# The last eight patch pairs as a group of six and a group of two, each engine with its own list of closing steps

## The diff under test

The last group of 8 pairs becomes a group of 6 pairs (96 rows, scanned in five batches) and a group of 2 pairs (32 rows), called final. The final group has code of its own (`f_...`): it works in buffers lent from the ring slot that pair 29 has left, and in the banks of PSUM that the pairs used; it spreads its step sizes over the state lanes with a selecting product of 32-bit numbers in place of three bf16 parts, and multiplies the decay rates in on VectorE; it scans in two batches, and its output product is collected in four quarters of a bank that one more product joins. From pair 30 on, each engine follows a written list of steps of its own. The last two pairs keep the order that the pairs before them have, and are interleaved with the chain of the group of 6; the unread products are gone. The order of loads from memory is not edited.

```diff
@@ -41,14 +41,16 @@
 SR = ROWS_E + OWN
 
 
-GROUP_PAIRS = (8, 8, 8, 8)
+GROUP_PAIRS = (8, 8, 8, 6)
+FINAL_PAIRS = 2
 CLASS_AT = 4
 SECOND_HALF = (0, 1, 1)
 HIGH_COPIES = ((0, 0), (0, 1), (1, 0), (1, 1), (0, 2), (1, 2)), ((0, 0), (0, 1), (1, 0), (0, 2), (1, 1), (1, 2))
 SCAN_LAG = 2
 OUTPUT_LAG = 1
-SCAN_TILES = BANK // (max(GROUP_PAIRS) * 2 * OWN)
-assert set(GROUP_PAIRS) == {8} and sum(GROUP_PAIRS) == NPAIR and max(GROUP_PAIRS) * 2 * OWN <= 128 and not any(n % 2 for n in GROUP_PAIRS)
...
@@ -59,7 +61,7 @@
         self.last = first_pair + pairs - 1
         self.T = 2 * pairs if pairs else 1
         self.M = self.T * OWN
-        starts = [0, 3, 7, 11, 15, 19, 22, NT]
+        starts = [0, 5, 10, 15, 20, NT] if self.M == 96 else [0, 3, 7, 11, 15, 19, 22, NT]
         self.batches = list(zip(starts, starts[1:]))
         self.nb = len(self.batches)
         self.b0 = batches_before
...
@@ -70,17 +72,23 @@
 
 def make_groups():
     groups, pair, token, batches = [], 0, 0, 0
-    for i, pairs in enumerate((0,) + GROUP_PAIRS):
+    for i, pairs in enumerate((0,) + GROUP_PAIRS + (FINAL_PAIRS,)):
         g = Group(i, pair, pairs, token, batches)
         groups.append(g)
         pair, token, batches = pair + pairs, token + g.T, batches + g.nb
-    return groups
-
-
-GROUPS = make_groups()
-GROUP_OF = {n: g for g in GROUPS for n in range(g.p0, g.p0 + g.np)}
+    return groups[:-1], groups[-1]
+
+
+GROUPS, FINAL = make_groups()
+GROUP_OF = {n: g for g in GROUPS + [FINAL] for n in range(g.p0, g.p0 + g.np)}
 TMAX = max(g.T for g in GROUPS)
 MMAX = TMAX * OWN
+FT, FM = FINAL.T, FINAL.M
+F_STAT = (FINAL.g, FINAL.g + 1, FINAL.g + 1)
+FTILES = NT // 2
+FBATCHES = ((0, FTILES // 2), (FTILES // 2, FTILES))
+assert FM == QUAD
+CHUNK = 2
 
 
 def group_hooks(g):
...
@@ -100,34 +108,55 @@
                 ("output", i - SCAN_LAG - OUTPUT_LAG)]
         hooks.append([(name, j) for name, j in step if 0 <= j < g.nb])
         hooks[-1] += second.get(i, [])
-        hooks += 0 * wait if g is not GROUPS[-1] else []
     hooks += [["quantise"]] + 2 * wait + [["quant_turn"], ["ffn", "finish"], ["store"]]
     return [[(s if isinstance(s, tuple) else (s, 0)) + (g,) for s in hook] for hook in hooks]
 
 
-def last_steps(g):
-
-    names = ("center unread1 attn_turn unread1 project unread5 soften step_bias token_turn unread1 step_size "
-             "softplus0 copy_bc0 spread0 stack0 softplus1 stack_rest0 split0 decay0 spread1 copy_bc1 decay1 "
-             "split1 scan0 spread2 stack1 read0 decay2 stack_rest1 spread3 output0 scan1 decay3 scan2 spread4 "
-             "spread5 output1 read1 output2 decay4 spread6 output3 scan3 read2 read3 decay5 scan4 output4 "
-             "decay6 read4 scan5 output5 read5 scan6 output6 unread4 read6 quantise quant_turn ffn finish "
-             "store")
-    parts = [(name.rstrip("0123456789"), name) for name in names.split()]
-    return [(step, int(name[len(step):] or 0), g) for step, name in parts]
+CLOSING = {
+    "PE": ("mix28 place29 kq30.0 kq30.1 v29.0 v29.1 v29.2 mix29 step_bias attn_turn project kq30.2 f_open f_own0 f_own1 "
+           "token_turn turn30 step_half0 bc_half0 kq31.0 score30 step_half1 spread0 kq31.1 bc_half1 v30.0 place30 "
+           "f_own2 spread1 v30.1 v30.2 spread2 turn31 v31.0 score31 v31.1 out0 spread3 place31 mix30 out1 v31.2 spread4 "
+           "mix31 out2 f_attn_turn f_project out3 out4 out5 out6 f_step_bias f_token_turn out7 out8 out9 f_step_size "
+           "out10 out11 f_bc f_spread0 quant_turn f_spread1 f_join_bias ffn f_output0 f_output1 f_output2 f_output3 "
+           "f_join f_quant_turn f_ffn "),
+    "ACT": ("place29 copy_v29 attn_turn center project soft_exp soft_deviation copy_kq30 token_turn softplus0 stack0 "
+           "softplus1 copy_bc0 stack_rest0 score30 place30 copy_bc1 decay0 stack1 copy_kq31 stack_rest1 f_copy_own "
+           "copy_v30 decay1 score31 decay2 place31 copy_v31 f_center f_attn_turn f_attn_deviation decay3 decay4 "
+           "f_soften f_soft_deviation f_token_turn f_softplus quantise f_copy_bc f_decay0 quant_turn f_decay1 "
+           "f_quantise f_quant_turn store f_store "),
+    "DVE": ("center logits soft_stats soft_rows turn30 resid step_half0 parts step_half1 decay0 score30 decay1 scan0 "
+           "read0 turn31 decay2 score31 scan1 read1 scan2 decay3 decay4 f_center read2 f_logits scan3 f_soften "
+           "f_normalise read3 scan4 f_resid read4 product_stats f_delta quantise_rows f_drop0 f_input0 f_scan0 f_drop1 "
+           "f_read0 f_input1 f_scan1 f_read1 f_part f_product_stats finish f_quantise_rows f_finish "),
+    "POOL": ("keep_own30 carry keep_own31 split_second f_tables f_carry "),
+}
+
+
+def closing_steps(engine):
+
+    last = GROUPS[-1]
+    steps = []
+    for name in CLOSING[engine].split():
+        step, _, part = name.partition(".")
+        word = step.rstrip("0123456789")
+        number = step[len(word):]
+        if word in ("kq", "v", "place", "turn", "score", "mix", "copy_kq", "copy_v", "keep_own"):
+            steps.append((word, int(part or 0), int(number)))
+        else:
+            steps.append((word, int(number or 0), FINAL if word.startswith("f_") else last))
+    return steps
 
 
 def schedule():
 
     order, waiting = [("fold", 0, None)], []
     ends = {g.last: g for g in GROUPS if g.np}
-    final = NPAIR - 1
 
     def hook():
         if waiting:
             order.extend(waiting.pop(0))
 
-    for n in range(final):
+    for n in range(FINAL.p0):
         if n == CLASS_AT:
             waiting += group_hooks(GROUPS[0])
         for part in range(3):
...
@@ -156,33 +185,8 @@
                 order.append(("mix", 0, n - 1))
                 waiting += group_hooks(ends[n - 1])
             hook()
-
-    last = ends[final]
-    order.append(("kq", 0, final))
-    hook()
-    order.append(("place", 0, final - 1))
-    order.append(("kq", 1, final))
-    order.append(("copy_kq", 0, final))
-    order.append(("mix", 0, final - 2))
-    hook()
-    order.append(("v", 0, final - 1))
-    order.append(("turn", 0, final))
-    hook()
-    order.append(("v", 1, final - 1))
-    order.append(("score", 0, final))
-    hook()
-    order.append(("v", 2, final - 1))
-    order.append(("copy_v", 0, final - 1))
-    order.append(("v", 0, final))
-    order.append(("place", 0, final))
-    order.append(("v", 1, final))
-    order.append(("v", 2, final))
-    order.append(("copy_v", 0, final))
-    order.append(("mix", 0, final - 1))
-    order.append(("mix", 0, final))
     for steps in waiting:
         order += steps
-    order += last_steps(last)
     return order
 
...
@@ -299,6 +303,26 @@
 
         mean_of = attn[0:DH, 0:DH]
 
+
+        LENT = (GROUPS[-1].last % RING) * 3 * PIECE
+        lent_cols = [LENT]
+
+        def lent(columns, rows=128):
+            at = lent_cols[0]
+            lent_cols[0] += columns
+            assert lent_cols[0] <= LENT + 3 * PIECE
+            return ring[0:rows, at:at + columns]
+
+        f_sel = lent(FTILES * 128, DH)
+        f_a, f_db = (lent(NT * OWN * (FT + 1)) for _ in range(2))
+        f_y = lent(NT * FM)
+        f_attn, f_e, f_xs, f_own, f_resid, f_bv, f_h1b, f_xn, f_o = (lent(D, FM) for _ in range(9))
+        f_part = lent(D)
+        f_bc = lent(2 * FM)
+        f_delta, f_dexp, f_xsT, f_attnT = (lent(2 * FM, DH) for _ in range(4))
+        f_neglam = lent(NT)
+        f_st6, f_mv, f_ve, f_rstd, f_z, f_eps = (lent(n, FM) for n in (18, 6, 3, 3, 3, 2))
+
         bv_rows, by_token = rows[0:TMAX, :, :], to_rows[0:TMAX, :]
         rows2, ones2 = rows[QUAD:QUAD + 2, 0, :], to_rows[QUAD:QUAD + 2, :]
...
@@ -326,6 +350,8 @@
         ps_o = psum("ps_o")
         ps_w = [psum(f"ps_w{i}") for i in range(3)]
         STEP_BANKS, BC_BANKS, REP_BANKS = (ps_w[1], ps_o), (ps_w[2], ps_w[0]), (ps_w[1], ps_w[2], ps_w[0])
+        F_STEP, F_TURN, F_ROWS = ps_kq, ps_att, ps_v
+        F_REP = (ps_att, ps_v)
         OWN_COLS = slice(BANK - D, BANK)
         SCORE = slice(3 * 128, 3 * 128 + NB)
...
+
+        def f_tiles(t, i):
+
+            t0, t1 = FBATCHES[i]
+            w = OWN * (FT + 1)
+            return t[:, 2 * t0 * w:2 * t1 * w].rearrange("p (j t) -> p j t", t=FT + 1)[:, :, 1:]
 
         small = [
             (p128[:, :], a["p128"]), (p96[:, :], a["p96"]), (rows1, a["rows1"]), (rows2, a["rows2"]),
...
@@ -599,20 +638,21 @@
                         last.wait_op(weighed, n + 1, "sem-ge")
                 last.then_inc(placed_ps, 1)
 
-            def own(g):
+            def own(g, chunks=range(KT)):
 
                 pe.wait_ge(fold_copied, 4 * KT)
                 pe.wait_ge(x_kept, g.last + 1)
-                for k in range(KT):
+                for k in chunks:
                     last = mm(ps_mix[0:g.M, OWN_COLS], xown[:, g.g % 2, k, 0:g.M], pf[:, k, :], False, False)
-                last.then_inc(own_ps, 1)
+                if chunks[-1] == KT - 1:
+                    last.then_inc(own_ps, 1)
 
             def mix(n):
 
```

(265 more changed lines are left out.)

229 lines of the change are left out of this document (191 added, 38 removed).

## The computation

```python
flat = patches(x)                                        # (64, 64, 768)
q, k, v = (einsum('bnf,nfd->bnd', flat, W) + b for W, b in ((Wq, bq), (Wk, bk), (Wv, bv)))   # weights differ by patch n
scores = einsum('bnd,cnd->nbc', q, k) / sqrt(192)        # attention over the images, patch by patch
attn = einsum('nbc,cnd->bnd', softmax(scores), v)
att = layernorm(attn) * ln_g + ln_b + flat @ p1_w + p1_b
h = softmax(((((att @ w0 + b0) @ w1 + b1) @ w2 + b2) @ w3 + b3) @ w4 + b4 + att @ p2_w + p2_b)
h = concat([cls_tok, h], axis=1)                         # 65 tokens
xs = layernorm(h)
delta = softplus(xs @ Wd.T + bd);  Bt, Ct = xs @ WB.T, xs @ WC.T
# state (192 x 16) per image, run over the 65 tokens in order
state[t] = exp(-delta[t] * lam) * state[t-1] + delta[t] * Bt[t];   y[t] = state[t] * Ct[t]
h = h + y.reshape(..., 192 * 16) @ Wout.T + bout
xq = int8(clip(round(layernorm(h) / 0.02)))
return h + (xq @ weight_t) * 2e-4 + bias
```

## Baseline

| what | value |
|---|---|
| time, median of 3 runs | 466.01 us (465.44 to 467.05) |
| span of the profiled execution, slowest core | 462.2 us |
| span of the other cores | 458.0 to 461.8 us |
| TensorE busy | 391.0 us (85%) |
| VectorE busy | 135.4 us (29%) |
| ScalarE busy | 122.7 us (27%) |
| moved from memory | 137.58 MB |

### Profiler output for the unedited kernel

The page is one execution under the profiler, slowest core; times in us unless marked ns, Lnnn a source line. Parts: engine busy times, 40 slices in busy tenths (PEclk is TensorE's granted clock), DMA queues, the critical chain, the costliest instruction groups (busy, mean ns, idle before and its releaser), DMA issues.

```text
span 462.2 us, 11303 instructions; the slowest of 8 cores (458.0 to 462.2 us)
## 1 busy us (share of the span) xinstructions
PE 391.0 (85%) x4556; PEld 291.9 (63%) x4556; DVE 135.4 (29%) x391; ACT 122.7 (27%) x445; POOL 29.0 (6%) x84
## 2 busy tenths in 40 slices
PE   0999989889976898998668889996889899979875
PEld 0999876565644566776445667764556577656674
DVE  4000110123220348520001477300014592101494
ACT  1021021116220256121002473211113732111561
POOL 0000000001000001100010020000100200100030
PEclk9999999989997999999879999999789999999858
DMA  7999999999999999999999999999999999992000
GB/s 198 346 296 359 327 341 324 346 330 344 330 334 336 336 329 341 337 334 335 331 339 337 338 324 336 338 332 335 341 328 341 344 329 337 332 330 82 1 1 9
DMA packets 23229, 138.72 MB, mean 300 GB/s; under 512 B 2805, under 2 KB 3530, under 8 KB 14602
## 3 DMA queue, kind: packets, MB, share of 16 engines
q1 hardware_dynamic: 22224, 137.09, 88.8%
q10 hardware_dynamic: 954, 0.89, 0.7%
HBM read 137.58 MB, written 0.40 MB: 299 GB/s over the span
## 4 chain that ended last, share of the span: by engine, by line
PE 42%; DMA 42%; DVE 6%; ACT 3%; issue 3%; POOL 2%; SPq 1%; ACTq 0%; POOLq 0%
DMA ring<-in_wkq 40%; PE ps_w L449 15%; PE ps_kq L449 11%; PE ps_o L449 8%; PE ps_v L449 3%; DMA ring<-in_w3t 2%; PE ps_mix L449 2%; DVE work L1112 2%; PE ps_att L449 2%; ACT d_stack L887 1%; PE ps_att L579 1%; SPq L434 1%; DVE work L1104 1%; DVE work L1122 1%; POOL d_part L1207 1%
## 5 line engine op out<-in xcount | busy, mean ns | idle before, releaser
L449 PE MATMUL ps_kq<-ring,xring 128*8 128x96 f32 (+1 forms) x2328 | 126.0, 294 | 36.4 <-DMA ring<-in_wkq 36.1
L449 PEld LDWEIGHTS ps_kq<-ring,xring 128*8 128x8 f32 (+1 forms) x2328 | 93.5, 112 | 56.2 <-issue 48.7
L449 PE MATMUL ps_v<-ring,xring 128*64 128x192 f32 x744 | 81.6, 341 | 1.1 <-DMA ring<-in_wv 1.1
L1017 DVE TENSOR_TENSOR kT_sb<-ps_att,p 96x256 f32<-96x256 f32 x32 | 13.5, 421 | 171.3 <-PE ps_att L579 171.3
L449 PEld LDWEIGHTS ps_v<-ring,xring 128*64 128x64 f32 x744 | 45.5, 137 | 22.7 <-issue 16.0
L449 PE MATMUL ps_o<-wout,work 128*128 128x192 f32 (+1 forms) x240 | 43.0, 345 | 0.9 <-DVE work L1122 0.5
L896 ACT ACTIVATE work<-ps_w,neglam 128x128 f32<-128x128 f32 (+1 forms) x120 | 32.4, 349 | 23.7 <-DVE work L1104 23.4
L449 PEld LDWEIGHTS ps_o<-wout,work 128*128 128x128 f32 (+1 forms) x240 | 33.9, 178 | 3.6 <-DVE work L1122 1.9
L1112 DVE TENSOR_TENSOR_SCAN work<-work 128x544 f32<-128x544 f32 (+5 forms) x35 | 33.4, 955 | 1.1 <-ACT work L896 1.0
L825 ACT ACTIVATE probT<-ps_att 128x16 f32<-128x16 f32 x32 | 5.9, 183 | 100.2 <-PE ps_att L449 100.1
L814 ACT ACTIVATE prob<-ps_att,smax 40x64 f32<-40x64 f32 x32 | 9.9, 309 | 80.7 <-DVE smax L1028 80.5
(11 more groups left out here) (160 smaller groups left out, 349.1 us busy)
## 6 DMA issues: line engine op xcount, KB each, us to landing
ring<-in_wkq SPq DMA_DIRECT2D x64, 1152.0 KB, 28.1
ring<-in_wv SPq DMA_DIRECT2D x63, 576.0 KB, 27.2
xring<-in_x SPq DMA_DIRECT2D x16, 768.0 KB, 28.8
ring<-in_w3t SPq DMA_DIRECT2D x3, 768.0 KB, 12.0
work<-in_w2t SPq DMA_DIRECT2D x1, 2304.0 KB, 20.3
wout<-in_w1t SPq DMA_DIRECT2D x1, 2304.0 KB, 27.2
wout<-in_wout SPq DMA_DIRECT2D x1, 2304.0 KB, 24.9
ring<-in_w SPq DMA_DIRECT2D x1, 576.0 KB, 6.4
```

The lines of the kernel that those rows point to most:

```text
L449: return nc.tensor.matmul(o, l, r, start=start, stop=stop, skip_group_check=True)
L1017: v.tensor_tensor(kT_sb[:, :, :, :].rearrange("p h e c -> p (h e) c"), ps_att[0:DH, 0:256].rearrange("p (i c) -> p i c", c=NB), bk[:, n, : ...
```

## Timing with the edit

Slower: a run takes 0.69% more time than it did.

The changed kernel takes 469.84 us (median of 11 runs, 467.63 to 471.31), the kernel before 465.68 us on the same chips (11 runs). The ratio is 1.0069, with a 95% interval of 1.0037 to 1.0100: the change makes the kernel slower by 0.7%, about 3.2 us; the medians alone lie 4.2 us apart, and the ratio is estimated from all the runs. I had forecast 463.5 us.

What follows compares the result with a forecast made beforehand. After the loads, one chain of dependent steps was taken as the bound. The terms ended at 461, 1 us earlier; with up to 2 us from the clock, 2.5 us was taken off, giving 463.5 us, between 458 and 470.

Steps and rivals of the forecast that it cites:

- The group of 6 can begin at 413 us, and its scan near 424: Early group's chain: start at 413.0 us once pair 29's values are copied, scan near 424, product over near 442.
- About 8 us of it stand ahead of the last mix: TensorE, between products of pairs 30 and 31: early group's chain moves the last mix from 426.7 to about 435 us.
- Step sizes of the final group near 444.5 us: After the last mix: ten further output chunks at 0.39 us a tile, then final step sizes ready near 444.5 us.
- From the step sizes to the end 16.5 us: Final group: spread 1.5, two scan batches 5.5, last half output 2, joining and quantising 4.5, store 3.1; end at 461.
- Denser work keeps the clock at full speed, worth up to 2 us: Tail: clock of 0.50 between 440 and 445 us would stay at 1.00, worth up to 2 us.
- The strongest way to the other side: TensorE: some 11 us more small products, fixed order holding the last pairs; 5 us of holds gives 469; slower 0.32.

## Afterwards

### Why the prediction was wrong

The prediction was 463.5 us, faster by 2.5 us; measured was a ratio of 1.0069, slower by about 3.2 us.

**The main cause.** The chain of the group of 6, up to its spreads and first output tiles, is put between the products of the last two pairs, and this puts the centering behind the last mix back by 12.2 us (from 12.42 to 24.66 us after pair 29 is done, medians over the cores), while the final group of 32 rows shortens everything from that centering on by only 8.1 us (from 35.40 to 27.33 us). 12.2 less 8.1 leaves the some 4 us by which the stretch from pair 29 to the end grows (47.82 to 52.00 us). Twelve products that nobody reads, put ahead of the last mix, moved that centering 3.7 us back and took the time from 1.0069 to 1.0178 of the kernel before; and with less work there on TensorE, ScalarE and VectorE, which moved it 2.9 us forward, the ratio fell to 1.0021. These are pieces of the chain of core 0 of the changed kernel from the centering of the group of 6 on, which begins as soon as pair 29 is done (start us, us, what):

```profile
413.31 0.38 PE ps_w L673 x2
413.71 0.34 ACT xsT L1048
414.05 0.04 issue
414.09 0.91 PE ps_w L486 x4
415.02 0.42 DVE e_sb L1314
...
418.81 1.61 PE ps_w L486 x8
420.42 1.74 PE ps_kq L486 x36
422.16 0.21 PE ps_att L486 x8
422.37 0.85 PE ps_o L486 x4
423.22 0.21 PE ps_w L486 x5
423.43 1.74 PE ps_kq L486 x36
425.17 0.87 PE ps_w L486 x4
```

Up to 418.81 us the chain runs over all the engines through centering, projection and softmax of the group of 6. Pair 31's first products (`ps_kq`, x36) start at about 420.4 us, when nearly all of the loads had landed; in the kernel before, the two halves of these products ran on core 0 as their data came, from 411.8 and 415.1 us. From there on the products of the pairs and those of the group of 6 (`ps_w`, `ps_o`) take turns. TensorE hardly waits: these are the stretches of core 0 from the moment when pair 29 is done to the centering behind the last mix, before and after (us; busy time of TensorE and of its weight loads, VectorE, ScalarE, GpSimd; granted clock; DMA).

```profile
412.03:423.69 11.66, 10.45 (x146) 6.95 (x143) 0.88 (x5) 1.75 (x6) 0.00 (x0) 1.00 0.47 171
...
412.83:437.49 24.66, 23.62 (x281) 16.26 (x282) 14.44 (x37) 13.62 (x55) 4.02 (x10) 1.00 0.21 73
```

The stretch is 13.0 us longer on this core, and TensorE is busy for 13.2 us more of it, in 135 more passes.

**Step by step.**

- *The group of 6 can begin at 413 us, and its scan near 424.* Right: 412.8 and 424.4 us on core 0. But "its product is over near 442" was not: it was over at 447.6 us. Its batches take turns with the pairs' products on TensorE; its last reading of states starts only at 445.36 us.
- *About 8 us of it stand ahead of the last mix.* This is the term that failed. The delay was 12.2 us. In the timeline of core 0 the pieces that I had counted (turns, projection, step sizes, spreads, first output tiles) add up to some 10 us of TensorE's time. Left out were the six own-product chunks of the final group with its opening products, some 3 us, and the last key and query products, the turn and the scores of pair 30, some 2 us, which the new list puts behind the end of pair 29 and the kernel before had ahead of it. These are sums of rows that overlap a little; together they gave the 13.2 us of busy time. Waiting was not what I had missed: TensorE was idle for 1.0 us of the stretch, and for 1.2 us before.
- *Step sizes of the final group near 444.5 us.* Measured 448.1 us on core 0. From the centering on they take 10.65 us, as long as for 128 rows (10.82). This part is a row of short dependent steps, and steps of the group of 6 stand among them in the lists: on core 0 the step-size products (`ps_kq`) began 1.7 us after their input was copied, behind 12 output passes of the group of 6, and the step sizes came 1.0 us after their last input (447.1 us), behind the row statistics of the group of 6, which waited for its output product. How long the part takes without them no run shows.

```profile
443.40 2.23 PE L486 MATMUL ps_o<-wout,work 128*96 128x192 f32 x12
443.51 0.22 ACT L1142 ACTIVATE ring<-ps_att 96x64 f32<-96x64 f32 x1 [0.77 <-PE ps_att L788]
...
445.46 0.79 PE L486 MATMUL ps_kq<-ring,p 96*96 96x32 f32 x8
...
447.65 0.36 DVE L1217 BATCH_NORM_STATS2 st<-ps_o 96x6 f32<-96x192 f32 x1 [1.75 <-PE ps_o L486]
```

- *From the step sizes to the end 16.5 us.* Right as a sum: 16.5 us on core 0, with the store shorter than I had it (2.2 us in place of 3.1) and the other parts a little longer or shorter.
- *Denser work keeps the clock at full speed, worth up to 2 us.* The clock was kept: 1.00 up to 450 us on core 0, where the kernel before had 0.50 between 435 and 445 on core 7. What that was worth by itself no run shows; it is part of the 8.1 us, and the time did not fall by it. The low clock came back in the final output product, with a mean of 0.88 from 450 to 455 and of 0.78 from 455 to 460 us on core 0.
- *The strongest way to the other side: waits of one group's chain hold the last pairs; with 5 us of such holds 469 us.* The direction and the size came true, with 4 us more ahead of the last mix and a median of 469.8 us, but the way only in part: the 4 us were products that I had left out or counted too small, and not waits of TensorE.

**What the other runs exclude.** With half of the scans of the group of 6 left out on VectorE the time was the same (1.0065), so the scans in VectorE's list are not the limit. With such unread products put back into the last stage, as the kernel before had them, it did not fall (1.0091), so they are not what is missing. With the lists changed so that the pairs go first, the last mix came some 5 us earlier and the kernel was 3.9% slower than before: the scans of the group of 6 then began 10 us later, with little beside them. Some 5.5 us of that loss came from another choice in the same lists, the final output product behind the quantising of the group of 6. So that run shows that this order is worse, and that the final group needs both chains; it does not show that every other order is.

**Where work was taken away and no time came back.** With 3.9 us of TensorE's work ahead of the last mix left out, the centering behind it came 1.4 us earlier at full clock, and the ratio was 1.0083. The next limit is in ScalarE's list, where steps of the group of 6 stand ahead of the pair's copy. The Trainium skill says on the page "TensorE: Matmul & The Clock Gate", in the section on the architectural detail of the array, that the queues of ScalarE and VectorE are strictly first in, first out; the trace agrees, as that copy started at 427.58 us right behind four of the copies of the group of 6, though its source had been complete since 423.1 us. With less on ScalarE and VectorE alone the centering came 0.2 us forward; with less on all three engines it came 2.9 us forward.

**Open.** TensorE's products fill the stretch, but the lists of the other engines are so close behind that they can't be priced alone: 3.9 us less of TensorE's work gave 1.4 us, some 4.7 us more gave 3.7 us. Whether a list between the change's and the one with the pairs first, or the step sizes of the final group ahead of the last output tiles of the group of 6, would be faster than the kernel before was not tried.

### What to carry to other kernels

A tail that is one long chain can be cut by starting part of it earlier, but only if the engines have room where it is put; count in the trace the busy time and the lists of all in-order engines between the moment when the early part can start and the moment when the last input is ready, and set that delay against what the late part really saves. A smaller last part shortened what grows with its columns (here spreads and scans, 9.3 us) and not the row of short dependent steps ahead of them (10.65 against 10.82 us), among which steps of the earlier part stood. Two orders of the same work are best compared by marks in the trace: the 24.66 us from the centering of the group of 6 to that of the final group agreed within 0.02 us on seven of eight cores, where the interval of the ratio of times is 0.3% wide to either side.

### What the runs showed of the hardware

Work taken from TensorE can make a kernel slower. With the output product of the group of 6 made small, TensorE was busy for 3.03 us of the stretch from 435 to 440 us on core 0, the granted clock there was 0.50 (1.2 GHz) from 440 on, and the spreads behind took 2.80 us in place of 1.52; the kernel was 0.8% slower than the change with more work. The Trainium skill states in "TensorE: Matmul & The Clock Gate", in the section on what is actually happening, that the throttled state is the default one and that activity releases it; these stretches agree. It also hits only some cores: with unread products at the end three of eight cores had the low clock and five had not, 4.2 against 1.94 us for the same stretch, and as the slowest core sets the time the gain on the five was worth nothing.

Output passes with 32 weight columns, which here go in turn to four quarters of a bank, are much cheaper than those with 128: 24 passes took 1.18 us at full clock (core 1 of the kernel with unread products at the end) and 2.15 us at half, against 3.54 us at full clock for 18 passes with 128 columns in the kernel before. In the changed kernel 24 such passes took 1.5 to 2.15 us.

```profile
452.61 1.18 PE L486 MATMUL ps_mix<-wout,ring 128*32 128x192 f32 x24
```
